# Late shells of a graph-convolution kernel: row sums ahead of xh, degrees ahead of xl, split transfers

### Which function is being tuned?

```python
HW = jnp.einsum('bnf,fo->bno', x, W)
A_norm = relu((adj + adj.T) * 0.5)
D = jnp.sum(A_norm, axis=1)
d = jnp.where(D > 0, D ** -0.5, 0.0)
L_norm = jnp.eye(N) - d[:, None] * A_norm * d[None, :]
out = relu(jnp.einsum('nm,bmo->bno', L_norm, HW))
y = layernorm(x + out, axis=-1)      # eps 1e-5, no scale or shift
```

### What was edited?

For k >= 10 ScalarE runs `row_sum(k)` ahead of `x_hi(k - 1)`, and VectorE runs `degree_sum(k)` ahead of `x_lo(k - 1)`. The column sums of tile 14 are issued within the products of tile 11 and not 12, those of tile 15 within tile 12 and not behind it. Each far shell comes in two transfers (rows, then columns), on two semaphores, and the load of X of the tile before stands between the two. X of tiles 0 to 2 is loaded one shell later than before. `far_sums(4)` moves ahead of `degree_sum(3)`, `x_lo(4)` ahead of the first column add of shell 5, and the ScalarE normalizations of units 0 and 1 move behind all of `z_relu`.

```diff
@@ -34,9 +34,10 @@
 XRING = 6
 ORING = 3
 AHEAD = 2
-X_PROMPT = 3
 X_LATE = 13
+LATE = 10
 LAST = 3
+COLUMNS_IN = {11: (13, 14), 12: (15,)}
 V_SPLIT = 6
 
 
@@ -47,6 +48,18 @@
         return [[(k, j, False) for j in range(k, T)] + [(j, k, True) for j in range(k, T)]]
     near = [(k, j, False) for j in range(k, OWN)] + [(j, k, True) for j in range(k, OWN)]
     return [near, [(j, k, False) for j in range(OWN, T)] + [(k, j, True) for j in range(OWN, T)]]
+
+
+def load_parts(k, T, OWN):
+
+    return [len(part) for part in shell_parts(k, T, OWN)] if k < OWN else [T - k, T - k]
+
+
+def load_blocks(k, T, OWN):
+
+    tiles = sum(shell_parts(k, T, OWN), [])
+    first = load_parts(k, T, OWN)[0]
+    return [tiles[:first], tiles[first:]]
 
 
 def shell_sizes(T, OWN):
@@ -160,7 +173,7 @@
 
         w_in = sem("w_in")
         x_in = [sem(f"x{k}_in") for k in range(T)]
-        shell_in = [[sem(f"shell{k}_in{part}") for part in range(1 + (k < OWN))] for k in range(T)]
+        shell_in = [[sem(f"shell{k}_in{part}") for part in range(2)] for k in range(T)]
         consts = sem("consts")
         table_loaded = sem("table_loaded")
         t_ready = sem("t_ready")
@@ -223,9 +236,9 @@
         @block.sync
         def _(sp):
 
-            x_after = [[] for k in range(T)]
-            for m in range(T):
-                x_after[m if m < X_PROMPT else m + 1 if m < X_LATE else T - 1].append(m)
+            def x_load(m):
+                sp.dma_start(X[:, m], x[m]).then_inc(x_in[m], 16)
+
             at = 0
             for k in range(T):
                 if frees[k] is not None:
@@ -239,13 +252,15 @@
                         sp.wait_ge(v_rest, v_rests(old, T, OWN))
                         sp.wait_ge(row_summed, old - OWN + 1)
                 start = places[k]
-                for part, s in zip(shell_parts(k, T, OWN), shell_in[k]):
-                    block_of = adj[at * P * P:(at + len(part)) * P * P].rearrange("(p c) -> p c", p=P)
-                    sp.dma_start(shells[:, start * P:(start + len(part)) * P], block_of).then_inc(s, 16)
-                    start += len(part)
-                    at += len(part)
-                for m in x_after[k]:
-                    sp.dma_start(X[:, m], x[m]).then_inc(x_in[m], 16)
+                for part, (n, s) in enumerate(zip(load_parts(k, T, OWN), shell_in[k])):
+                    block_of = adj[at * P * P:(at + n) * P * P].rearrange("(p c) -> p c", p=P)
+                    sp.dma_start(shells[:, start * P:(start + n) * P], block_of).then_inc(s, 16)
+                    start += n
+                    at += n
+                    if part == 0 and 0 < k <= X_LATE:
+                        x_load(k - 1)
+            for m in range(X_LATE, T):
+                x_load(m)
             sp.dma_start(Wsb[:, :], W).then_inc(w_in, 16)
             for u, (b, t0, t1) in enumerate(units):
                 sp.wait_ge(out_ready[u], 1)
@@ -360,9 +375,11 @@
                 near_sum(j)
             x_hi(OWN - 1)
             for k in range(OWN, T):
-                if k > OWN:
+                if OWN < k < LATE:
                     x_hi(k - 1)
                 row_sum(k)
+                if k >= LATE:
+                    x_hi(k - 1)
                 if k + AHEAD < T:
                     near_sum(k + AHEAD)
             x_hi(T - 1)
@@ -394,9 +411,9 @@
                 if u:
                     z_relu(u - 1)
                 y_copied(u)
-                if u - 2 in ACT_UNITS:
-                    normalized(u - 2)
             z_relu(len(units) - 1)
+            for u in ACT_UNITS:
+                normalized(u)
 
         @block.vector
         def _(dve):
@@ -444,6 +461,7 @@
 
             def far_sums(k):
                 dve.wait_ge(shell_in[k][0], 16)
+                dve.wait_ge(shell_in[k][1], 16)
                 dve.tensor_tensor(far_row(k), far_row(k), tiles(k, k, k, True, T - k), ALU.add).then_inc(row_added, 1)
 
             def degree_sum(k):
@@ -488,21 +506,27 @@
                 if k + 1 < OWN:
                     near_sums(k + 1)
                     own_column(k + 1)
+                if k == OWN - 1:
+                    far_sums(OWN)
                 degree_sum(k)
                 own_diagonal(k)
-            far_sums(OWN)
             far_lo(OWN - 1)
             degree_sum(OWN)
             for part in range(len(v_parts(OWN, T))):
                 column_adds(OWN, part)
             for k in range(OWN + 1, T):
                 far_sums(k)
+                if k == OWN + 1:
+                    x_lo(k - 1)
                 if k < T - 1:
                     column_adds(k, 0)
-                x_lo(k - 1)
+                if OWN + 1 < k < LATE:
+                    x_lo(k - 1)
                 if len(v_parts(k, T)) > 1:
                     column_adds(k, 1)
                 degree_sum(k)
+                if k >= LATE:
+                    x_lo(k - 1)
             x_lo(T - 1)
 
             def statistics(u):
@@ -604,7 +628,8 @@
                     last = products(m, u)
                     if u == NB - 2:
 
-                        column_sums(m + 2)
+                        for k in COLUMNS_IN.get(m, (m + 2,)):
+                            column_sums(k)
                 last.then_inc(main_done, 1)
 
             pe.wait_ge(consts, N_CONSTS)
@@ -620,7 +645,6 @@
             column_sums(OWN + 1)
             for m in range(OWN, T - LAST):
                 all_products(m)
-            column_sums(T - 1)
             for m in range(T - LAST, T - 1):
                 wait_for_operands(m)
                 products(m, 0)
@@ -667,7 +691,7 @@
             packed[rows] = np.concatenate(
                 [np.concatenate([adj_tiles[order[i], :, order[j], :].T if transposed else adj_tiles[order[i], :, order[j], :]
                                  for i, j, transposed in part], axis=1).reshape(-1)
-                 for k in range(T) for part in shell_parts(k, T, OWN)])
+                 for k in range(T) for part in load_blocks(k, T, OWN)])
         in_maps.append({
             "in_x": np.ascontiguousarray(x_tiles[group * NB:(group + 1) * NB][:, order].transpose(1, 2, 0, 3)),
             "in_adj": packed[rows], "in_W": W})
```

### What did one profiled run look like?

One profiled execution on the slowest core, in us unless ns is written; L12 is line 12 of the kernel. 1 busy time (PEld: TensorE's weight loads), 2 busy tenths in 40 slices (PEclk: granted clock), 3 DMA queues, 4 the chain that ended last, 5 costly groups with the idle time before them and its releaser, 6 DMA issues.

```text
span 104.5 us, 1151 instructions; the slowest of 8 cores (101.0 to 104.5 us)
## 1 busy us (share of the span) xinstructions
PE 71.4 (68%) x328; PEld 54.2 (52%) x328; DVE 64.8 (62%) x140; ACT 57.2 (55%) x131; POOL 22.0 (21%) x33
## 2 busy tenths in 40 slices
PE   0030573978968909439999879999996499986200
PEld 0010551554734704327988768788883287875100
DVE  0031741684957579998896978887643202677881
ACT  4020087186586998271892665667743226499500
POOL 7000002002020052307202224433212000333630
PEclk9999999589999999975599999999999859999965
DMA  2998999999999999989999999996000000002222
GB/s 38 262 259 260 325 320 285 292 358 355 327 292 289 338 332 333 316 309 343 312 317 319 342 319 333 356 313 208 26 0 0 0 0 0 0 0 100 100 100 100
DMA packets 6052, 23.19 MB, mean 222 GB/s; under 512 B 672, under 2 KB 1312, under 8 KB 4896
## 3 DMA queue, kind: packets, MB, share of 16 engines
q1 hardware_dynamic: 6048, 23.14, 69.2%
HBM read 22.09 MB, written 1.05 MB: 221 GB/s over the span
## 4 chain that ended last, share of the span: by engine, by line
DMA 37%; PE 19%; DVE 14%; ACT 13%; issue 7%; SPq 4%; POOL 3%; POOLq 1%; DVEq 0%; ACTq 0%
DMA shells<-in_adj 25%; PE psum L581 16%; DMA X<-in_x 12%; DVE far_sum L434 4%; ACT far_sum L388 3%; SPq L244 3%; PE psum L632 3%; POOL d L270 2%; DVE V L478 2%; ACT unread L345 2%; ACT xh L309 2%; ACT psum L330 2%; DVE xl L412 2%; DVE shells L447 2%; DVE S_lo L406 2%
## 5 line engine op out<-in xcount | busy, mean ns | idle before, releaser
L581 PE MATMUL psum<-S_hi,xh 128*128 128x512 f32 (+1 forms) x60 | 24.4, 406 | 6.8 <-DVE xl L412 6.8
L270 POOL TENSOR_TENSOR d<-degree,mhalf 128x1 f32<-128x1 f32 x16 | 13.4, 839 | 63.3 <-DVE degree L457 33.1
L581 PE MATMUL psum<-S_hi,xl 128*128 128x512 f32 (+1 forms) x60 | 22.3, 372 | 0.0
L581 PE MATMUL psum<-S_lo,xh 128*128 128x512 f32 (+1 forms) x60 | 22.3, 372 | 0.0
L577 PE MATMUL psum<-S_own,xd 128*128 128x512 f32 (+1 forms) x40 | 16.3, 544 | 6.4 <-ACT xd L302 6.4
L581 PEld LDWEIGHTS psum<-S_hi,xh 128*128 128x128 f32 x60 | 12.3, 205 | 9.5 <-DVE xl L412 8.3
L309 ACT ACTIVATE xh<-X,d 128x512 fp32r<-128x512 f32 x12 | 8.7, 723 | 15.5 <-POOL d L270 5.9
L577 PEld LDWEIGHTS psum<-S_own,xd 128*128 128x128 f32 x40 | 7.2, 193 | 12.5 <-ACT xd L302 8.0
L412 DVE SCALAR_TENSOR_TENSOR xl<-X,d,xh 128x512 fp32r<-128x512 f32 x12 | 9.0, 750 | 7.2 <-ACT xh L309 7.2
L581 PEld LDWEIGHTS psum<-S_hi,xl 128*128 128x128 f32 x60 | 12.3, 204 | 1.8
L581 PEld LDWEIGHTS psum<-S_lo,xh 128*128 128x128 f32 x60 | 12.4, 206 | 1.1
(11 more groups left out here) (41 smaller groups left out, 73.6 us busy)
## 6 DMA issues: line engine op xcount, KB each, us to landing
shells<-in_adj SPq DMA_DIRECT2D x5, 1536.0 KB, 12.5
X<-in_x SPq DMA_DIRECT2D x16, 256.0 KB, 13.3
shells<-in_adj SPq DMA_DIRECT2D x1, 1408.0 KB, 14.6
shells<-in_adj SPq DMA_DIRECT2D x1, 1280.0 KB, 13.3
shells<-in_adj SPq DMA_DIRECT2D x1, 1152.0 KB, 8.0
shells<-in_adj SPq DMA_DIRECT2D x2, 512.0 KB, 8.9
shells<-in_adj SPq DMA_DIRECT2D x1, 1024.0 KB, 12.0
shells<-in_adj SPq DMA_DIRECT2D x1, 896.0 KB, 12.0
```

The costliest lines, as they stand in the source:

```text
L270: pool.tensor_tensor(d[:, k:k + 1], degree[:, k:k + 1], mhalf[:, 0:1], ALU.pow).then_inc(d_ready, 1)
L581: last = pe.matmul(Y[u], xs[:, n % XRING, b * F:(b + 1) * F], S[:, n, t0 * P:t1 * P], start=False, stop=(m == T - 1 and i == 2))
```

### What were the times without the change?

| | |
|---|---|
| time, median of 3 runs | 107.48 us (107.3 to 108.85) |
| the profiled execution, its own time | 107.05 us |
| its span on the slowest core (core 4) | 104.5 us |
| spans of the other cores | 101.0 to 104.0 us |
| TensorE matmul busy | 71.4 us (68%) |
| VectorE busy | 64.8 us (62%) |
| ScalarE busy | 57.2 us (55%) |
| GpSimd busy | 22.0 us (21%) |

### Faster or slower?

The kernel now needs 2.0% more time.

The changed kernel took 110.00 us (median of 4 runs, 109.23 to 110.63) against 107.53 us for the kernel before: a ratio of 1.0205, 95% interval 1.0115 to 1.0295. It is slower; whether by over 2% the interval leaves open.

A forecast was written before the change was run, and what follows sets the result against it. The end was taken as set by TensorE, with two idle stretches left, and by the tail of small steps to the last store. Gains of 1.0 + 0.3 + 0.1 = 1.4 us gave 106.1 us, range 104.7 to 107.7.

The forecast's parts named there:

- The split transfers: Loads of far shells and X: same bytes with X earlier, 0 to 0.3 us gained, counted as 0.1 us.
- The late shells: Last tiles: xl of tile 15 ready about 1.0 us sooner, TensorE's two waits shrinking from 2.4 to about 1.2 us.
- The clock: TensorE matmuls behind the second wait: a shorter wait may soften the lower granted clock, another 0.3 us gained on average.
- the late stage: TensorE around the last tiles: 1.0 us from xl being ready sooner plus 0.3 us from the clock.
- the tail: Small steps up to the last store: relu up to 0.8 us sooner, VectorE gaining about 0.3 us, counted as zero.
- The way to the other side: Stores of units 2 to 4 queue behind unit 1's, far shells come later: 108.5 us; slower by over 2%: 0.07.

### Why was the prediction wrong?

The main cause of the slower time is the new order of the loads. 256 KB of X now stand ahead of the last byte of each far shell of tiles 4 to 13 (a far shell is the part of `adj` that VectorE adds up for one tile), and VectorE waits for that byte. With these loads alone the kernel took 107.41 us against 105.85 us (ratio 1.0191, 1.0116 to 1.0265). With them put back in the changed kernel the ratio fell from 1.0205 to 1.0015 (0.9973 to 1.0058). Of the two halves of that edit the position of X cost 0.9% alone (1.0088, 1.0028 to 1.0148), and the split into two transfers did not show (1.0019, 0.9959 to 1.0080). The early `far_sums(4)`, VectorE's add of shell 4, is the second cause.

Point by point:

- **"The split transfers carry the same bytes with X earlier: 0 to 0.3 us gained."** This is the step that failed most. The same bytes do not mean the same landings: X of tile 3 landed at 35.5 us in place of 37.2, but shell 4 at 37.7 in place of 36.5, and shell 7 at 53.9 in place of 50.8. 256 KB at the 321 GB/s of this kernel is 0.8 us, and every shell with one more X ahead of it lands later by that (once, it does not add up from shell to shell). The DMA engines were full until 72 us, so what is put ahead of a shell delays it, and VectorE's waits for shells between 36 and 72 us grew from 1.0 to 4.5 us. With X moved ahead and nothing else, X of tile 3 landed 4.8 us earlier and shells 4 to 6 landed 0.7 to 1.3 us later than with the split alone. The Trainium skill, page "DMA: Bandwidth & Descriptors", section "Two DMAs through the same engine are not ordered", says that within one queue of one DMA engine descriptors start in order. The landings of the trace agree with that.
- **`far_sums(4)` ahead of the degree of tile 3 was not costed at all.** In the kernel before shell 4 landed at 36.5 us and VectorE had work up to 37.2 us, so the later place of the add was free, and the earlier one made the degree wait for the shell and for the add of 1.75 us. Alone it cost 0.6% (1.0061, 1.0031 to 1.0092). With the loads of the change it costs more, as X then delays the very shell that the degree waits for: over the cores VectorE waited 0.7 us for shell 4 with this edit alone and 1.8 us in the changed kernel. There the degree of tile 3 came at 39.7 us in place of 36.8, and the space of shell 4, which shell 7 is loaded into, came free about 2 us later: shell 7 was issued at 44.7 us in place of 42.6. Between 45 and 48 us the DMA engines were then busy for only 0.75 to 0.94 of the time. With the loads of the change but the add back in its place, shell 7 was issued at 42.4 us and the engines were busy for 0.96 or more.

| ratio to the kernel before, the rest of the change in place | loads as before | loads of the change |
|---|---|---|
| `far_sums(4)` late | 1.0003 | 1.0111 |
| `far_sums(4)` early | 1.0015 | 1.0205 |

- **The late shells: xl of tile 15 "about 1.0 us sooner".** This term failed too. The two waits of TensorE ahead of tiles 14 and 15 did shrink, from 0.96 and 1.44 us to 0.37 and 0.22 (1.2 us in all had been forecast, and 0.6 us was left). But xl of tile 15 was ready 19.6 to 19.7 us behind the add of shell 10, and before it had been 19.0 to 19.6. TensorE only waits elsewhere: xl now stands behind a degree that waits for a column sum behind three of the four batches of the tile before. That is a loop of 3.58 us for each of three tiles, where TensorE needs 3.0 to 3.1 us, so about 1.5 us are lost there.
- **The clock, "another 0.3 us on average".** This is all that the late shells gave. Around the end of the second wait the granted clock of four cores of eight went to 1.2 GHz for 3.4 us, and from the add of shell 10 to the third copy of Y these took 27.8 to 28.5 us. The other four stayed at 2.4 GHz and took 26.6 to 27.3. In the changed kernel all eight stayed at 2.4 GHz and took 27.2 to 27.3. That is 0.3 us on the mean of the cores, as forecast, but 1.2 us on the slowest, and the slowest sets the time. With the late shells, the earlier column sums and `x_lo(4)` as the only changes the kernel took 106.34 us against 107.12 us (0.9886, 0.9769 to 1.0003). The prediction's 1.3 us for the late stage would be 0.988, and that the two are close is luck: a term of 1.0 us that measured nothing, and a term of 0.3 us that was worth more on the cores that count.
- **"I count the tail as zero."** Missed by about 0.8 us. That VectorE gains a little (0.3 us were forecast, and from the third copy of Y to its end it took 10.4 us in place of 10.9) and that the stores leave close together was foreseen, but not that the bunch itself takes time. SyncE issues the stores in the order of the units. On the slowest core unit 0 was only ready at 101.7 us, behind all of the relu, and unit 1 at 103.25 us. So five stores were issued within 3.35 us in place of 9.0, the last of them 0.66 us behind VectorE's last instruction in place of 0.03, and it also took 0.4 us longer to land. In all the span ended 3.3 us behind VectorE in place of 2.1 (medians of the cores). Without the loads and the early `far_sums(4)`, the change took 107.16 us with the late normalizations and 106.34 us with the early ones, against 107.12 us before (ratios 1.0003 and 0.9886). The late stores thus gave back nearly all that the late shells had won.
- **The way to the other side** that the prediction named (late stores, and far shells that come later, 108.5 us) is the way it went, but at 110.0 us: neither the early add nor the emptier DMA queue was in it. It was given 7 in 100.

So the path to the result is, as ratios to the kernel before and each step on top of the last (measured on three chips): late shells 0.9886, late normalizations 1.0003, loads 1.0111, early `far_sums(4)` 1.0205.

What stays open: the DMA engines moved 308 GB/s between 10 and 70 us in the changed kernel, and 317 to 325 in all others. Between 45 and 48 us, behind the later issue of shell 7, they moved 269 in place of 349, which is under a third of the missing bytes. Between 48 and 60 us they were busy for 0.98 of the time and yet moved 295 in place of 320, and the runs do not show why. The loads alone (1.9%, or 1.5% by the medians) also cost more than the order and the split added (1.1%), and more than the same loads on top of the rest of the change (1.1%); the intervals overlap, so whether there is more to it can't be said.

### What carries over to other kernels?

Where the DMA engines are full, the order of the queue is the schedule: put ahead only what is waited for first, and read the landing of each transfer beside the time at which its reader gets to it. If a reader waits for both halves of a split transfer, whatever stands between the halves delays it by its full bytes. And before an instruction is moved forward in an engine's fixed order, look whether what it waits for has landed by then, and what stands behind it; an output left for later on one engine can hold up every store behind it. When a wait gets shorter, look whether the work that it waited for is ready sooner, or whether the waiting has only moved.

### What did the runs show of the hardware?

- Half-size transfers cost little in a full queue. With 24 transfers in place of 12 (7780 packets in place of 6052) the rate between 10 and 70 us was 317 GB/s, and 319 on the same chip with 12 transfers and another order; the ratio to the kernel before was 1.0019 (0.9959 to 1.0080). The Trainium skill, page "DMA: Bandwidth & Descriptors", section "Bandwidth", advises transfers of at least 1 MiB, beside measurements of transfers issued by GpSimd. The halves here were 64 to 768 KB, issued by SyncE with many in flight, and halving them lowered the rate by no more than about 1%.
- The clock behind a short idle stretch differs from core to core. Around the end of the waits of 0.96 and 1.44 us cores 0, 4, 6 and 7 went to 1.2 GHz for 3.4 us, and cores 1, 2, 3 and 5 stayed at 2.4 GHz. With the loads of the change alone and with the split alone, which have the same waits, three and four cores of eight fell. In four kernels with the late shells, where the waits were 0.34 to 0.37 and 0.21 to 0.23 us, no core of 32 did. The runs show this side by side; no run changed the waits alone.
